# Graph attention on one core: transposing and spreading the scores as three bf16 parts, with the q spread moved

## The diff under test

The scores are no longer transposed and spread in float32. ScalarE rounds them to bf16 (the high part), VectorE subtracts that from the scores, ScalarE rounds the rest (the middle part), VectorE subtracts again (the low part). The three parts are regrouped into two halves of heads, each 96 columns (3 parts of 8 chunks by 4 heads). TensorE transposes the halves with two bf16 matmuls and spreads them with eight bf16 matmuls whose contraction over 96 rows adds the parts up again in PSUM. The float32 matmuls of before contract over 64 rows and stand in two row halves of the array. On TensorE the q spread of the next block moves from in front of the bias to behind `turn_max`, and `give_back` moves in front of the transposition. On ScalarE `cast_place` now stands in front of `copy_scores`, which copies 256 columns of 96 partitions in place of 128 columns of 128.

```diff
@@ -593,8 +593,9 @@
 
         GAP = 3 * W
         HALF = HEADS // 2
+        THREE = 3 * C * HALF
         identb = tile("identb", [P, P], BF16)
-        sel_head = tile("sel_head", [P, HALF, P])
+        sel_head = tile("sel_head", [P, HALF, P], BF16)
         sel_feat = tile("sel_feat", [HEADS, HC, HEADS])
         we = tile("we", [P, G * HEADS])
         ident16 = tile("ident16", [P, P], BF16)
@@ -621,7 +622,9 @@
         prod = tile("prod", [P, C, DIM])
         qk = tile("qk", [P, C * HEADS])
         sc = tile("sc", [P, SLOTS, C * HEADS])
-        sct = tile("sct", [P, 2, P])
+        scp = tile("scp", [P, 2, 3, C, HALF], BF16)
+        rest = tile("rest", [P, 2, C, HALF])
+        sct = tile("sct", [THREE, 2, 2, P], BF16)
         ml = tile("ml", [P, HEADS])
         md = tile("md", [P, C, HEADS])
         above = tile("above", [P, C * HEADS])
@@ -646,7 +649,8 @@
         mt_ps, back_ps, mbt_ps = ps_max[:, 64:72], ps_max[:, 72:80], ps_max[0:HEADS, 128:256]
         sf_ps = ps_scale[:, 0:128]
         me_ps, bias_ps = ps_scale[:, 384:448], ps_scale[:, 448:512]
-        hot_ps, place_ps, sct_ps = ps_turn[:, 0:128], ps_turn[:, 128:256], ps_turn[:, 256:384]
+        hot_ps, place_ps = ps_turn[:, 0:128], ps_turn[:, 128:256]
+        sct_ps = ps_turn[0:THREE, 256:512].rearrange("p (j e) -> p j e", e=P)
         num_ps, den_ps = ps_node[:, 256:384], ps_node[AUXD:AUXROWS, 384:512]
 
         made, we_in, tables, moved = (sem(s) for s in ("made", "we_in", "tables", "moved"))
@@ -655,6 +659,8 @@
         kv_in = [[sem(f"kv_in{k}_{ch}") for ch in range(C)] for k in range(SLOTS)]
         q_in = [sem(f"q_in{k}") for k in range(2)]
         hot_widened, place_cast = sem("hot_widened"), sem("place_cast")
+        high_made, rest_made, middle_made, low_made = (sem(s) for s in (
+            "high_made", "rest_made", "middle_made", "low_made"))
         (hot_made, hot_turned, hot_copied, place_made, place_turned, place_copied, bias_made, q_spread, prod_made,
          qk_made, sc_made, sc_turned, sct_made) = (sem(s) for s in (
              "hot_made", "hot_turned", "hot_copied", "place_made", "place_turned", "place_copied", "bias_made",
@@ -669,7 +675,7 @@
              "short_made", "less_made", "gain_made", "den_scale_made"))
         (node_summed, count_copied, nodes_made, scale_spread, scaled, placed, added) = (sem(s) for s in (
             "node_summed", "count_copied", "nodes_made", "scale_spread", "scaled", "placed", "added"))
-        MADE = 15
+        MADE = 16
         block = c.enter_context(nc.Block())
 
         def q_use(s):
@@ -713,12 +719,12 @@
             nc.gpsimd.memset(ones_row[:, :], 1.0).then_inc(made, 1)
             nc.gpsimd.memset(turn[:, :], 0.0).then_inc(made, 1)
             pool.wait_ge(made, 10)
-            for j in range(2):
-                pool.wait_ge(made, 10 + j)
+            for part in range(3):
+                pool.wait_ge(made, 10 + part)
                 nc.gpsimd.affine_select(out=sel_head[:, :, :].rearrange("p h (c w) -> p h c w", w=W),
                                         in_=sel_head[:, :, :].rearrange("p h (c w) -> p h c w", w=W),
-                                        compare_op=ALU.not_equal, fill=1.0, base=-(C * HEADS + HALF) * j,
-                                        pattern=[[-1, HALF], [-HEADS, C], [0, W]], channel_multiplier=1
+                                        compare_op=ALU.not_equal, fill=1.0, base=-C * HALF * part,
+                                        pattern=[[-1, HALF], [-HALF, C], [0, W]], channel_multiplier=1
                                         ).then_inc(made, 1)
             nc.gpsimd.affine_select(out=sel_feat[:, :, :], in_=sel_feat[:, :, :], compare_op=ALU.not_equal, fill=1.0,
                                     base=0, pattern=[[0, HC], [-1, HEADS]], channel_multiplier=1).then_inc(made, 1)
@@ -783,6 +789,20 @@
                     dve.wait_ge(qk_made, s.nth)
                     dve.wait_ge(bias_made, s.nth)
                     nc.vector.tensor_tensor(sc[:, s.slot, :], qk[:, :], bias_ps, ALU.add).then_inc(sc_made, 1)
+
+                def by_half(t, k):
+                    return t[:, k, :].rearrange("p (c j h) -> p j c h", j=2, h=HALF)
+
+                def take_high(s):
+                    dve.wait_ge(high_made, s.nth)
+                    s.freed(dve, middle_made, 1)
+                    nc.vector.tensor_tensor(rest[:, :, :, :], by_half(sc, s.slot), scp[:, :, 0, :, :], ALU.subtract
+                                            ).then_inc(rest_made, 1)
+
+                def take_middle(s):
+                    dve.wait_ge(middle_made, s.nth)
+                    nc.vector.tensor_tensor(scp[:, :, 2, :, :], rest[:, :, :, :], scp[:, :, 1, :, :], ALU.subtract
+                                            ).then_inc(low_made, 1)
 
                 def run_max(j):
                     def run(s):
@@ -879,7 +899,8 @@
                 steps(dve, sh.BLOCKS, SLOTS, [
                     (3, run_max(0)), (3, run_max(1)), (3, own_max), (2, products), (3, above_score),
                     (4, scale_nodes), (4, load_bases), (3, node_max), (2, add_up), (3, load_first), (4, shrink),
-                    (3, raise_max), (2, add_bias), (4, merge), (0, place_one), (0, hot_one),
+                    (3, raise_max), (2, add_bias), (4, merge), (2, take_high), (0, place_one), (0, hot_one),
+                    (2, take_middle),
                     (3, messages), (3, fall_short)], w)
                 dve.wait_ge(added, 2 * (w + 1) * sh.BLOCKS)
                 next_pass(nc, dve, sh, env, (turn, wrap, by, step), (moved, tables), w)
@@ -960,13 +981,13 @@
                     nc.tensor.transpose(mt_ps, mnew[:, :], ident[0:HEADS, 0:HEADS]).then_inc(m_turned, 1)
 
                 def turn_scores(s):
-                    pe.wait_ge(sc_made, s.nth)
+                    pe.wait_ge(low_made, s.nth)
+                    pe.wait_ge(middle_made, s.nth)
                     pe.wait_ge(place_copied, s.nth if isinstance(s.n, int) and s.n == sh.BLOCKS - 1 else s.nth + 1)
                     alone(pe)
                     for j in range(2):
-                        at = slice(C * HEADS * j, C * HEADS * (j + 1))
-                        last = nc.tensor.matmul(sct_ps[at, :], sc[:, s.slot, :], ident[:, :], start=True, stop=True,
-                                                tile_position=(0, C * HEADS * j))
+                        last = nc.tensor.matmul(sct_ps[:, j, :], scp[:, j, :, :, :].rearrange("p a c h -> p (a c h)"),
+                                                ident16[:, :], start=True, stop=True)
                     last.then_inc(sc_turned, 1)
 
                 def mask(j):
@@ -987,10 +1008,9 @@
                     pe.wait_ge(sct_made, s.nth)
                     for h in range(HALF):
                         for j in range(2):
-                            own = slice(C * HEADS * j, C * HEADS * (j + 1))
-                            last = nc.tensor.matmul(ps_bc[j][:, h * P:(h + 1) * P], sel_head[own, h, :],
-                                                    sct[own, s.slot % 2, :], start=False, stop=h == HALF - 1,
-                                                    skip_group_check=True, tile_position=(C * HEADS * j, 0))
+                            last = nc.tensor.matmul(ps_bc[j][:, h * P:(h + 1) * P], sel_head[0:THREE, h, :],
+                                                    sct[:, s.slot % 2, j, :], start=False, stop=h == HALF - 1,
+                                                    skip_group_check=True)
                             if h == HALF - 1:
                                 last.then_inc(bc_made[j], 1)
 
@@ -1019,7 +1039,7 @@
 
                 steps(pe, sh.BLOCKS, SLOTS, [
                     (2, mask(0)), (2, mask(1)), (3, spread_max), (3, near_max), (4, spread_scale), (4, put_nodes),
-                    (3, turn_near), (1, spread_q), (2, bias), (3, turn_max), (2, turn_scores), (3, give_back),
+                    (3, turn_near), (2, bias), (3, turn_max), (1, spread_q), (3, give_back), (2, turn_scores),
                     (2, spread_scores), (0, turn_hot), (0, turn_place), (3, sum_up)], w)
 
         @block.scalar
@@ -1055,6 +1075,19 @@
                     nc.scalar.activation(scale_d[AUXD:AUXD + HEADS, :], fall[:, :], ACT.Exp,
                                          bias=env["zero_t"][0:HEADS, :], scale=-1.0).then_inc(den_scale_made, 1)
 
+                def take_high(s):
+                    act.wait_ge(sc_made, s.nth)
+                    s.freed(act, sc_turned, 1)
+                    s.freed(act, rest_made, 1)
+                    nc.scalar.activation(scp[:, :, 0, :, :], sc[:, s.slot, :].rearrange(
+                        "p (c j h) -> p j c h", j=2, h=HALF), ACT.Copy).then_inc(high_made, 1)
+
+                def take_middle(s):
+                    act.wait_ge(rest_made, s.nth)
+                    s.freed(act, sc_turned, 1)
+                    s.freed(act, low_made, 1)
```

(8 more changed lines are left out.)

## The computation

```python
q = (x @ Wq.T).reshape(N, H, C)
k = (x @ Wk.T).reshape(N, H, C)
v = (x @ Wv.T).reshape(N, H, C)
edge_bias = edge_attr @ We.T
scores = jnp.einsum('ehc,ehc->eh', q[dst], k[src]) / np.sqrt(C) + edge_bias
seg_max = jax.ops.segment_max(scores, dst, num_segments=N)
ex = jnp.exp(scores - seg_max[dst])
denom = jax.ops.segment_sum(ex, dst, num_segments=N)
alpha = ex / denom[dst]
msgs = v[src] * alpha[:, :, None]
out = jax.ops.segment_sum(msgs, dst, num_segments=N)
...
x = x + _L0_gnn_ref(h, edge_index, edge_attr_32, ...)      # the attention above
h = jnp.maximum(_layernorm(x, axis=-1), 0.0)
x = x + _L1_gnn_ref(h, edge_index, ...)                    # three graph convolutions with batch norms
```

## Baseline

| | |
|---|---|
| measured, 3 runs | median 5569.68 us (5555.57 to 5570.77) |
| profiled execution | 5559.84 us, span 5558.0 us |
| busy over the span: PE, PEld | 87%, 59% |
| busy over the span: DVE, ACT, POOL | 75%, 40%, 59% |
| mean granted TensorE clock | 0.809 of full speed |

### One profiled run, no edit

How to read it: one execution, slowest core, us unless ns; L and a number is a source line. 1 busy time by engine, 2 the same in 40 slices (tenths; PEclk the granted TensorE clock), 3 DMA queues, 4 the chain that set the end, 5 groups by cost and what they waited for, 6 DMA issues and landing times. The chain is left out here.

```text
span 5558.0 us, 150609 instructions
## 1 busy us (share of the span) xinstructions
PE 4817.5 (87%) x47267; PEld 3255.4 (59%) x47267; DVE 4195.3 (75%) x13032; ACT 2239.6 (40%) x5613; POOL 3279.8 (59%) x3387
## 2 busy tenths in 40 slices
PE   4689898898889898866996899998899995799995
PEld 2355555555555555544775677764577773577773
DVE  7577777777777777777996788874688886788886
ACT  6333333333333333373443344445444444444442
POOL 0577767767776777551000777770577773677771
PEclk9666667666676766656776999999999998999996
DMA  5544444444444444353333444443544445544446
GB/s 163 147 121 118 118 114 118 119 114 119 118 118 113 121 117 119 88 152 118 88 95 113 136 131 133 131 123 106 143 130 131 132 130 132 170 130 130 130 133 168
DMA packets 541827, 698.56 MB, mean 126 GB/s; under 512 B 210817, under 2 KB 425970, under 8 KB 541547
## 3 DMA queue, kind: packets, MB, share of 16 engines
q0 software_dynamic: 153168, 365.27, 24.1%
q1 hardware_dynamic: 388552, 331.95, 20.4%
HBM read 629.44 MB, written 67.37 MB: 125 GB/s over the span
## 5 line engine op out<-in xcount | busy, mean ns | idle before, releaser
L736 POOL DMA_INDIRECT at_kv<-kv_tab,at_idx x1568 | 1541.5, 983 | 595.8 <-issue 455.9
L2061 POOL DMA_INDIRECT ag_spill<-g_tab,ag_idx x945 | 922.0, 976 | 813.2 <-DMA ag_idx<-spill_tab 527.7
L2246 ACT ACTIVATE ag_msg<-ag_pair 128x768 bf16<-128x768 f32 x1080 | 845.9, 809 | 1307.5 <-PE ag_pair L2176 1226.3
L2185 PE MATMUL ag_sum<-ag_hot,ag_msg 128*128 128x240 bf16 x9720 | 1137.8, 267 | 0.5 <-DVE ag_msg L2115 0.5
L2185 PEld LDWEIGHTS ag_sum<-ag_hot,ag_msg 128*128 128x128 bf16 x9720 | 884.6, 98 | 297.4 <-issue 257.5
L2098 DVE TENSOR_SCALAR ag_hot<-iota_win,ag_node 128x240 bf16<-128x240 bf16 x3915 | 818.0, 296 | 0.0
L2067 POOL DMA_INDIRECT ag_spill<-g_tab,ag_idx x675 | 650.7, 964 | 205.6 <-issue 187.3
L2176 PE MATMUL ag_pair<-xs,ag_pick 128*32 128x384 bf16 x12960 | 679.8, 330 | 62.8 <-DVE ag_pick L2088 62.6
L2115 DVE CAST ag_msg<-ag_pair 128x768 bf16<-128x768 f32 x540 | 515.2, 954 | 142.4 <-PE ag_pair L2176 139.2
L2176 PEld LDWEIGHTS ag_pair<-xs,ag_pick 128*32 128x32 bf16 x12960 | 271.9, 96 | 296.5 <-issue 134.4
L2088 DVE TENSOR_SCALAR ag_pick<-ag_pick,iota_p 128x1024 bf16<-128x1024 bf16 x405 | 207.4, 512 | 272.2 <-DMA ag_pick<-slot_tab 272.2
(11 more groups left out here) (332 smaller groups left out, 8129.5 us busy)
## 6 DMA issues: line engine op xcount, KB each, us to landing
ag_pick<-slot_tab SPq DMA_DIRECT2D x135, 768.0 KB
rk_hi_bc<-hi_tab SPq DMA_DIRECT2D x45, 896.0 KB
ag_spill<-g_tab,ag_idx POOLq DMA_INDIRECT x1620
at_attr<-attr SPq DMA_DIRECT2D x196, 128.0 KB
at_qd<-q_tab SPq DMA_DIRECT2D x1568, 12.0 KB
at_kv<-kv_tab,at_idx POOLq DMA_INDIRECT x1568, 2.8
tr_dv<-dinv_tab SPq DMA_DIRECT2D x72, 256.0 KB
g_tab<-xs SPq DMA_DIRECT2D x48, 384.0 KB
```

The lines of the kernel that those rows point to most:

```text
L736: nc.gpsimd.indirect_dma_start(kv[:, s.slot, ch, :], None, env["kv_tab"], bass.IndirectOffsetOnAxis(ap=idx[:, s.slot, ch:ch + 1], axis=0)) ...
L2061: nc.gpsimd.indirect_dma_start(spill[:, k, o, :], None, table, bass.IndirectOffsetOnAxis(ap=idx[:, k, o:o + 1], axis=0)).then_inc(tail_in[ ...
L2185: last = nc.tensor.matmul(sum_ps[k][:, 0:WIN], row[:, part * DIM:(part + 1) * DIM], hot[:, k, ch, :], start=first and part == 0, stop=end ...
L2246: nc.scalar.activation(msg[:, p % 4, :, :], pair_ps[p % 3][:, :, 0:3 * DIM], ACT.Copy).then_inc(copied[p], 1)
```

## A guess before measuring

TensorE was taken to set the attention loop's pace (busy 538 of 600 us, clock 0.68). Saving 1.2 - 0.3 - 0.15, about 0.7 us, in 196 turns gives 137 us, less a little for the clock: 5445 us, range 5370 to 5530.

## On the chip

Run time stayed within half a per cent, up by 0.27%.

The changed kernel takes 5569.88 us against 5555.3 us before (20 runs each); the ratio is 1.0027, 95% interval 1.0015 to 1.0038. The forecast was 5445 us. Over whole executions the mean granted clock lay between 0.757 and 0.760 in the 20 runs after, and between 0.797 and 0.816 in 24 runs of the kernel before (0.809 in the profiled one), so the lower clock is not a matter of one run.

The account below looks back on a forecast made before the run.

Parts of the forecast that it names:

- The lighter matmuls: Attention loop, TensorE: bf16 transposition and spread in place of float32 take about 1.2 us a turn off the joining chain.
- The bias first, the parts under the q spread: Attention loop: scores come over 1 us earlier, the moved q spread hides 1.15 us of casts and subtractions; 0.3 us wait left.
- The copy: Attention loop, ScalarE's copy of the transposed scores: being wider, it costs 0.1 to 0.15 us more a turn.
- The sum: Attention loop, per turn: 1.2 - 0.3 - 0.15 = about 0.7 us saved, 137 us over 196 turns.
- The clock: the step that failed: TensorE's granted clock: only a little taken off the 137 us saving for a slower clock, giving 5445 us.
- The forecast's sentence on the other side: Attention loop: TensorE's clock falls to 0.58, 1.5 us a turn more against 0.7 saved, 5725 us; slower given 0.10.

## Afterwards

### Why the prediction was wrong

The main cause, outright: the change shortens a turn of the attention loop by 0.77 us at equal clock, but TensorE's granted clock in the loop falls from 0.68 to 0.55 of full speed, which costs 0.80 us a turn. The time stands still (5569.88 against 5555.3 us, ratio 1.0027) where 2% less was forecast. The fall starts with the moved q spread: that move alone, all in float32, took the clock to 0.60.

- **The lighter matmuls.** Forecast: 1.2 us of TensorE's work less a turn, with at most 0.94 us for the bf16 spread and 0.3 for the bf16 transposition. Measured: 1.03 and 0.42 us. The bound was taken from matmuls of a later stage, which ran at full clock (1.00 from 3200 to 3600 us); here both ran at half. By the means of the loop the saving is about 1.0 us, as the matmuls before ran partly at full clock. At half clock before and after it is 1.33 us (the spread from 2.08 to 1.03, the transposition from 0.70 to 0.42).
- **The bias first, the parts under the q spread.** Forecast: VectorE's wait of 1.0 us for the bias goes, the parts take about 1.15 us, and about 0.3 us of wait is left ahead of the transposition. Measured: 0.03 us for the bias and 0.29 us of wait left. The sizes were right, but not all of the account: the parts were done 2.03 us after the scores, as ScalarE took the first cast 0.79 us late, and the kernel before had waited 0.38 us ahead of the transposition too, so the wait left was no new cost. The hiding needs the moved q spread: with the parts kept and TensorE's whole old order put back, it waited 1.94 us a turn for them (5638.23 us).
- **The copy.** Forecast: 0.1 to 0.15 us for the wider copy of the transposed scores. The copy grew by 0.10 us (277 to 380 ns), but the give-back, a small TensorE step (0.59 us) that had covered the copy, now stood ahead of the transposition, and TensorE waited 0.55 us for the copy where it had waited 0.02. This wait was overlooked. In float32 the move of the give-back was expensive (115 us of the kernel's time); with the parts it was not, since putting the give-back behind the transposition again only moved the wait to ahead of the transposition (5568.62 us).
- **The sum.** Forecast: about 0.7 us a turn. At equal clock it is 0.77. That is near, but partly by luck: the new wait for the copy was left out, and so were the old wait ahead of the transposition and the larger saving at half clock, which make up for it. From these rows the estimate is 1.33 + 0.38 - 0.29 - 0.55 = 0.87 us, and turns at half clock measured 0.83 us (12.00 to 11.17).
- **The clock: the step that failed.** The sum took off "a little for a slower clock", about 12 us in all (the 5569.68 us known of the kernel before, less 196 turns x 0.7 = 137, is 5433; forecast were 5445). The clock fell to 0.55, and that cost 0.80 x 196 = 157 us. The forecast's sentence on the other side had priced a fall to 0.58, at 1.5 us a turn, as a case of one in ten: the right thing to fear, priced too high. It reasoned from a smaller busy share, and the busy share of TensorE hardly moved (90% to 89%). A matmul at half clock is busy for longer (the float32 spread 2.08 us, against 1.16 at full clock), so the share did not show the lighter work.

With the q spread moved alone, all in float32, the clock went from 0.68 to 0.60 and the kernel became 0.97% slower, though TensorE idled less (93 against 151 us of 1500) and turns at equal clock were shorter. The give-back's move, still in float32, took it to 0.58, and with the parts and their waits it is 0.55. The mean clock by the microsecond of the turn, counted from the start of ScalarE's copy of the scores (from the clock record of each trace, 400 to 1900 us; the last column holds only turns longer than 10 us), shows where it is lost:

```
us of the turn          0    1    2    3    4    5    6    7    8    9    10
before                0.64 0.64 0.64 0.66 0.79 0.82 0.78 0.71 0.64 0.63 0.50
q moved, float32      0.50 0.50 0.50 0.54 0.71 0.83 0.84 0.71 0.55 0.50 0.50
after                 0.50 0.50 0.50 0.53 0.66 0.66 0.66 0.54 0.50 0.50 0.50
after, waits filled   0.50 0.50 0.53 0.74 0.86 0.87 0.72 0.54 0.50 0.50 0.50
```

Before, full clock came most often in microseconds 4 to 6, but in some turns it reached the spread and the node sums (0 to 3) and the q spread and the bias (8 and 9) too. With the q spread moved the middle keeps it (0.83 and 0.84), and the rest falls to half clock: full clock comes only after the spread and most of the node sums, and is gone before the q spread begins. So it falls on the stretch in which VectorE works on the node maximum and is busier than TensorE (3.44 against 2.93 of 3.80 us in a turn of the kernel after), and the spread and the q spread do not get it.

That the clock holds the time back in the changed kernel itself is shown by the run that fills TensorE's waits with useless matmuls: 768 columns more a turn, clock 0.62, 5512.73 us, ratio to before 0.9903 where the change has 1.0027. At equal clock its turns are as long as those of the change (11.18 against 11.17 us at half clock); more of them get the higher clock. Work put on the chain from the scores to the node maximum did not do it: with each spreading matmul issued twice the clock was 0.58 and the time 5700.8 us. The rival, that the chain of casts and subtractions eats the gain, holds a smaller part: without them a turn at equal clock is 0.3 us shorter, and the kernel takes 5463.9 us, with a clock of 0.60 in the loop.

With the waits filled the clock rose from 0.55 to 0.62. The Trainium skill, "TensorE: Matmul & The Clock Gate", section "A second HAM failure mode: psum-queue depth-cycling", tells of a bf16 kernel cycling through PSUM banks, in which short idles between groups of matmuls, frequent enough, make the clock swing between its two levels. The filled waits agree with that. Two other runs show that idle time alone does not tell the clock: with the q spread moved in float32 the idle time fell and the clock fell with it, and with the parts kept and TensorE's old order put back it idled more than after the change (318 against 165 us of 1500) at a higher clock (0.63 against 0.55).

Open: why full clock is granted at just those microseconds; how the fall from 0.58 to 0.55 divides between the lighter matmuls and the new waits; and whether the changed values in the run with filled waits and in the one without the casts bear on the clock.

### What to carry to other kernels

Where TensorE's granted clock lies between its two levels, put a price on the clock before the sum of removed matmuls: compare turns of equal clock in the trace, and ask which part of the loop the full-clock stretch falls on, and on which it will fall in the new order. A reordering that removes idle time can still cost time if it leaves the heavy matmuls at half clock. Judge the two halves of such a change alone: here TensorE's new order cost 3.1% by itself in float32, and the bf16 parts gained nearly that in this order and lost 1.2% in the old one.

### What the runs showed of the hardware

- The granted clock of a loop can fall while TensorE's idle time falls too: with one step moved and every matmul unchanged, idle went from 151 to 93 us of 1500 and the clock from 0.68 to 0.60.
- Useless matmuls in waits can pay: in the changed kernel 768 more columns a turn took the clock from 0.55 to 0.62, and the ratio to the kernel before from 1.0027 to 0.9903.
- The clock can settle in several ways in one loop: with the bf16 parts and TensorE's old order, 73 turns ran at half clock (12.03 us each) and 57 at 0.8 or 0.85 (10.4 to 10.6 us).
